# Second attention of an eight-core transformer kernel: the value products of the step before move between the two score halves of a step

### Which function is being tuned?

```python
def _L1_attn_ref(x, w_attn, w_proj, embk, embv):
    B, T, C = x.shape
    H = 16
    d = C // H
    qkv = x @ w_attn
    q, k, v = jnp.split(qkv, 3, axis=2)
    ...
    idx = jnp.arange(T)
    rel = jnp.tril(idx[:, None] - idx[None, :])
    rk = embk[rel]
    rv = embv[rel]
    scale = 1.0 / np.sqrt(d).astype(np.float32)
    att = jnp.einsum('bhtd,bhsd->bhts', q, k) * scale + jnp.einsum('bhtd,tsd->bhts', q, rk)
    causal = idx[None, :] <= idx[:, None]
    att = jnp.where(causal[None, None], att, -jnp.inf)
    att = jax.nn.softmax(att, axis=-1)
    y = jnp.einsum('bhts,bhsd->bhtd', att, v) + jnp.einsum('bhts,tsd->bhtd', att, rv)
    y = y.transpose(0, 2, 1, 3).reshape(B, T, C)
    return y @ w_proj
```

### What does the change do?

In step s TensorE issued: scores half 0, items, scores half 1, items, values of s - 1, items. Now it issues: scores half 0, items, values of s - 1, items, scores half 1, items. No instruction is added or taken away, no wait is changed, and the other engines keep their order.

```diff
             for s in range(len(steps)):
                 for at in range(3):
-                    if at < 2:
-                        scores(s, at)
+                    if at != 1:
+                        scores(s, at // 2)
                     elif s:
                         values(s - 1)
                     for item in at_step[s][at]:
```

### Where does the old version spend its time?

How to read it: one execution, slowest core, us unless ns; L and a number is a source line. 1 busy time by engine, 2 the same in 40 slices (tenths; PEclk the granted TensorE clock), 3 DMA queues, 4 the chain that set the end, 5 groups by cost and what they waited for, 6 DMA issues and landing times. The chain is left out here.

```text
span 1173.0 us, 17981 instructions; the slowest of 8 cores (1165.0 to 1173.0 us)
## 1 busy us (share of the span) xinstructions
PE 1077.6 (92%) x6530; PEld 399.8 (34%) x6530; DVE 879.3 (75%) x1281; ACT 818.4 (70%) x1571; POOL 166.9 (14%) x416
## 2 busy tenths in 40 slices
PE   7968999999999999999999999876899689989886
PEld 3421222222222222222222222234677235455452
DVE  5898888888898898898898889014788687766112
ACT  2425888888888888888888888863554168777754
POOL 4020300000000000000000000704787110000000
PEclk9987999999999999999999999997999669999987
DMA  7637000002000002000000000011035789997400
GB/s 212 167 117 213 19 1 15 14 1 68 15 1 14 15 1 68 15 4 11 15 14 2 1 2 1 1 48 29 1 94 152 220 262 254 261 268 235 140 1 18
DMA packets 69333, 87.72 MB, mean 75 GB/s; under 512 B 8087, under 2 KB 63607, under 8 KB 68472
## 3 DMA queue, kind: packets, MB, share of 16 engines
q1 hardware_dynamic: 68670, 86.02, 26.0%
q10 hardware_dynamic: 320, 0.53, 0.2%
q0 software_dynamic: 256, 0.03, 0.0%
HBM read 52.43 MB, written 33.82 MB: 74 GB/s over the span
## 5 line engine op out<-in xcount | busy, mean ns | idle before, releaser
L753 ACT ACTIVATE b_PT<-b_pST 128x512 f32<-128x512 f32 x1024 | 555.3, 601 | 118.9 <-PE b_pST L684 93.0
L769 DVE TENSOR_REDUCE b_MX<-b_pS 128x2 f32<-128x1024 f32 x256 | 302.2, 1221 | 37.8 <-PE b_pS L495 37.8
L769 DVE TENSOR_REDUCE MX_first<-b_pS 128x2 f32<-128x1024 f32 x232 | 273.7, 1221 | 33.3 <-PE b_pS L495 33.3
L694 PE MATMUL b_pO<-b_PT,VR 128*32 128x512 f32 x2048 | 272.9, 605 | 0.9 <-ACT b_PT L753 0.7
L684 PE MATMUL b_pST<-QS_first,KS_first 98*128 98x512 bf16 (+1 forms) x768 | 234.2, 387 | 0.9 <-ACT b_PT L753 0.9
L684 PEld LDWEIGHTS b_pST<-QS_first,KS_first 98*128 98x128 bf16 (+1 forms) x768 | 59.1, 97 | 237.5 <-ACT b_PT L753 171.7
L495 PE MATMUL b_pS<-KS_first,QS_first 64*128 64x512 bf16 x720 | 116.6, 393 | 9.4 <-DVE MX_first L769 5.0
L628 POOL CAST b_NHI<-b_NEG 128x16 bf16<-128x16 f32 x16 | 3.1, 196 | 594.9 <-DVE b_NEG L778 593.2
L684 PE MATMUL b_pST<-b_QS,KS_first 98*128 98x512 bf16 (+1 forms) x256 | 78.1, 385 | 4.0 <-ACT b_PT L753 3.8
L1159 ACT ACTIVATE f_PT<-f_pST 128x256 f32<-128x256 f32 (+1 forms) x112 | 53.1, 479 | 34.2 <-PE f_pST L1104 33.9
L694 PEld LDWEIGHTS b_pO<-b_PT,VR 128*32 128x32 f32 x2048 | 40.8, 108 | 105.8 <-issue 104.0
(11 more groups left out here) (243 smaller groups left out, 1268.5 us busy)
## 6 DMA issues: line engine op xcount, KB each, us to landing
f_REL<-PS SPq DMA_DIRECT2D x16, 512.0 KB, 9.7
QKS<-a_PARTS SPq DMA_DIRECT2D x16, 384.0 KB, 3.4
BD_first<-RS SPq DMA_DIRECT2D x8, 768.0 KB, 6.5
PS<-BD_first SPq DMA_DIRECT2D x8, 768.0 KB, 9.8
RS<-f_RB SPq DMA_DIRECT2D x12, 512.0 KB, 12.2
f_BD<-RS SPq DMA_DIRECT2D x8, 768.0 KB, 7.9
PS<-f_BD SPq DMA_DIRECT2D x8, 768.0 KB, 9.1
QS_first<-QKS SPq DMA_DIRECT2D x72, 64.0 KB, 2.0
```

What stands on the lines that cost most here:

```text
L694: ins = nc.tensor.matmul(pO[DP * h:DP * (h + 1), :], value_weights(VR, j, u // UNITS * QUAD + h), PT[s % PTS][:, h, :], start=(j == 0), st ...
L753: nc.scalar.activation(PT[s % PTS][:, h, :], pST[n % ST_BANKS][:, :], ACT.Exp).then_inc(st_taken, 1)
L769: nc.vector.tensor_reduce(max_part(MX[u % 2], t, p, chunk), pS[n % S_TILES][:, :, :], AX_X, ALU.max).then_inc(item_taken, 1)
```

### How long did it take before?

| | |
|---|---|
| time, median of 3 runs | 1174.25 us (1172.8 to 1252.19) |
| profiled execution: its own time / its span | 1174.93 us / 1173.0 us |
| TensorE (PE) matmul busy | 1077.6 us, 92% |
| VectorE (DVE) busy | 879.3 us, 75% |
| ScalarE (ACT) busy | 818.4 us, 70% |
| GpSimd (POOL) busy | 166.9 us, 14% |
| second attention, by the trace of the slowest core | about 954 to 1129 us |

### What was predicted before the run?

TensorE's order of work was taken to set the pace in the second attention. Losses of 10 us in the last unit and 10 in the other three, less 5 for idle time, gave 15 us more: 1189 us, range 1178 to 1200.

### Faster or slower?

The kernel now needs 2.2% more time.

The kernel with the change took 1200.3 us (median of 4 runs, 1199.53 to 1202.59) against 1174.72 us before: ratio 1.0217, 95% interval 1.0198 to 1.0236. It is 25.6 us slower; whether by more than 2% the interval leaves open. The profiled execution took 1199.85 us, with a span of 1197.8 us on its slowest core.

A forecast was written before the change was run, and what follows sets the result against it.

The forecast's parts named there:

- the 5 us taken off for idle time: Second attention: waits on VectorE and DMA, part of TensorE's 15.5 us idle, should swallow some 5 us of the losses.
- the loss in narrower steps with items: First three units: narrower steps with items lose 0 to 0.3 us each; with full-width steps, about 3.4 us per unit.
- The ring in full-width steps: Values, half 1, ScalarE's take of half 1, values: 3.0 us a turn against 2.21 before, plus 0.18 for an item inside.
- The last unit: Its 18 steps without items lose about 10 us: 0.75 in a full-width step, 0.4 to 0.6 in narrower ones.
- run on without its gap of 0.56 us: Second attention: earlier values let ScalarE skip its idle before its first half, paying back each wait; not slower, 1172 us.
- The time over 2% slower: Second attention: about 1202 us if narrow steps with items lose 0.4 us as well; chance of over 2% slower 0.16.
- Starving alone, as a rival: Follow-up's rival: half 1 behind the values starves ScalarE, 1.0 us idle per full-width step; older values change nothing, 1195 to 1203.

### Why was the prediction wrong?

It forecast 1189 us with a range of 1178 to 1200; the kernel took 1200.3, against 1174.7 before. The direction and the mechanism were right. The size was not: 14.3 us forecast above these 1174.7, 25.6 measured. Two terms failed, the 5 us taken off for idle time and the loss in narrower steps with items. (A unit is four heads, a step one key tile of it; items are work for later units, which the last unit lacks.)

**Main cause.** With the values between the two score halves a step becomes a ring without overlap: the values of the last step wait for ScalarE's take of half 1, half 1 of this step stands behind the values, ScalarE's next take stands behind half 1. In full-width steps with items one turn is 3.07 us, against a mean of 2.56 before ((2.67 + 2.23 + 2.77) / 3). And a kernel in such a ring has less slack to make good what holds ScalarE up from time to time. The second attention grew from 166.9 to 191.9 us, which is 25.0 of the 25.6 us, and the time for which TensorE stands idle for ScalarE from 5.8 to 26.4 us (median of the cores). The last three units, compared because the clock at the start of the first one differs from run to run, grew from 122.1 to 143.1. With values that are one step older, at the same place, they took 131.3, and with these moved behind both halves 125.0: 11.8 of the 21.0 us hang on the wait for the newest take, 6.3 on the place, and 2.9 are left, with the older values' own price in them. A low clock at the start of the last unit (10.2, 6.8, 3.4 and no us in after, the two variants and before) is part of these numbers.

**The ring in full-width steps: right.** The prediction put one turn at 3.0 us, and 0.18 for an item inside it. The trace after has 2.90 us without items and 3.07 with. Moving the item out of the ring gave 2.86 to 2.90 us again. With items the loss was forecast as 0.4 us a step and was 0.5, because the one step of 2.76 us on which the forecast went was longer than the mean of 2.56.

**The last unit: right in sum, by luck.** 10 us were forecast, 9.8 measured (35.9 to 45.7). But only 5.1 us come from the twelve steps in its middle, 0.43 a step, at the low end of the 0.4 to 0.75 that the prediction put on a step. 0.7 come from the last two. 4.0 us come from its first four, by two things that the prediction did not have, a longer pause and a low clock. There TensorE waits for ScalarE's last burst, four Exp of the band's probabilities. The burst can only begin when ScalarE has taken half 1 of the step before. Before the change TensorE still had the values to issue behind that half; now the half is the last thing ahead of the wait. Before the change, at that place (PE, then the burst on ACT):

```profile
1093.45 0.63 PE L1104 MATMUL f_pST<-ident,f_BD 128*128 128x128 f32 x4 [1.00 <-ACT f_BD L1148]
...
1091.18 2.12 ACT L1148 ACTIVATE f_BD<-f_BD,f_MR 128x384 f32<-128x384 f32 x4
```

And after it:

```profile
1106.44 0.66 PE L1104 MATMUL f_pST<-ident,f_BD 128*128 128x128 f32 x2 [3.22 <-ACT f_BD L1148]
1107.03 1.93 PE L1115 MATMUL f_pO<-f_PT,EVR 128*32 128x512 f32 x8
```

The windows of the slowest core after the change, the 10.2 us from 1104.7 on and the rest of the unit (busy us of PE, PEld, DVE, ACT and POOL, then the granted clock, the DMA share and GB/s):

```profile
1104.70:1114.90 10.20, 7.83 (x42) 3.79 (x42) 0.68 (x2) 4.29 (x11) 0.00 (x0) 0.50 0.66 188
1114.90:1149.90 35.00, 27.52 (x239) 13.56 (x238) 0.00 (x0) 23.92 (x48) 0.00 (x0) 1.00 0.19 63
```

TensorE stood still for 3.22 us up to 1106.44. In this pause, at 1104.7, the granted clock fell to 0.50, its lower level of 1.2 GHz, and stayed there for 10.2 us; eight value matmuls took 1.93 us in place of 1.07. It was low there for 3.4 to 10.2 us on all 8 cores after the change, and on one of 8 before. A core with 3.4 us of it had a fourth unit of 43.8 us, the cores with 10.2 us a median of 45.8. When one item of each step had been moved, which leaves the order in this unit as it is, one core had the same pause (3.1 us) and no low clock, and took 42.4 us there. So up to 3.4 us of the 9.8 are clock, and at full clock the ring and the pause cost some 6.5 (42.4 - 35.9). By the Trainium skill, "TensorE: Matmul & The Clock Gate", section "What's actually happening", the array runs at one of two rates, 1.2 or 2.4 GHz, by how busy it has been; the trace agrees, with 0.50 and 1.00 and nothing between.

**What the narrower steps with items lose: too small, one of the two steps that failed.** The prediction gave them 0 to 0.3 us each and each of the first three units 3.4 us, 10 in all. The three units grew by 4.8, 4.5 and 6.8 us, 16.1 in all. The ring itself reaches into narrow steps more than was thought: the fifth step of the second unit, 384 columns wide, went from 1.40 to 2.56 us. And the prediction knew nothing of the bursts, four Exp on ScalarE of 2.1 us in all between two steps, four times a unit. Before, one step behind a burst was taken in 1.65 us, as the scores of the next halves were ready; after the change it took 2.59. With each Exp cut to one column in both kernels, so that a burst takes some 0.85 us, the fifth step still went from 1.41 to 2.56 us, but the other one only from 2.44 to 2.59. With this cut the change cost 3.7 and 5.2 us in the second and third unit: about 2 more in the two than forecast is the ring, and 2.4 more the interplay with the long bursts. In the last three units together that interplay is 4.6 us (21.0 to 16.4), with a difference in low clock in the last of them (10.2 and 6.8 us) inside. The first unit can't be divided so, as its low clock was 14.1 us long in one of the two kernels with this cut and 8.8 in the other.

**Idle time of before as a cushion: the other step that failed.** The prediction took 5 us off, as waits on VectorE and DMA, which it took to be in TensorE's 15.5 us of idle time, should swallow part of the new waits. On most cores the cushion was far smaller. On the slowest core before, these waits were 7.8 us (5.6 and 2.2) and on that of after 1.5, but the median of the 8 cores went only from 3.1 to 1.5: some 1.6 us were given back. The largest part of the old idle time was waiting for ScalarE already (5.8 us, median), and that is what the change made longer. TensorE's idle time as a whole went from 15.5 to 30.5 us (stage less busy time on the slowest cores, 175 - 159.5 and 196.3 - 165.8). Of the forecast's 10 + 10 - 5 the last unit came out at 9.8; the first three came out at 16.1, with all that was swallowed already inside, where 10 - 5 had been forecast. That is the miss of 11 us: 6 more in these three units than the 10, and the 5 that were taken off.

**The other ways out that the prediction named.** ScalarE was to run on without its gap of 0.56 us and pay each wait back; in full-width steps its gap grew to 1.00 us instead. The time over 2% slower was to come from narrow steps with items that lose 0.4 us. In the second unit three steps of 384 columns did lose 0.5 each (7.40 to 8.92 us together), most of it behind the burst, and three of 256 columns nothing (6.24 to 6.34), so the time came near the 1202 us of that sentence only in part by its road.

**Starving alone, as a rival: partly right.** That half 1 comes too late for ScalarE, whatever the values wait for, would have left the loss as it was when the values were made a step older. It left 9.2 of the 21.0 us in the last three units. With the bursts shortened as well, that kernel's second unit was at 41.7 us, where the old order with short bursts has 41.5 and the changed order 45.2: in that unit the place costs only behind a long burst.

The Trainium skill, "Perfetto Trace Analysis", section "Optimization Strategy", reads a gap that repeats over a stretch, on the engine that should be saturated, as a possible sign of too few buffers. Here TensorE's values waited for ScalarE's take again and again, 22.5 us in 46 waits, and with the same buffers it was 2.0 us in 8 when the values were one step older: the order in which TensorE issues made this gap.

What stays open: how the time divides in the first unit, whose length moves with a DMA of the maxima's rows (3.2 us of wait in the kernel before with short probabilities) and with a low clock at its start; and what the bursts would cost if they were gone and not only shortened.

### What carries over to other kernels?

Between a producer's last instruction and the instruction of the same engine that needs another engine's answer to it, count what else is issued: that is all the cover there is. If the consumer stands ahead of the producer's next half, cost a step as a closed ring, producer, other engine, consumer, and compare the ring with the busier engine's work. Then look for whatever interrupts either engine now and then, and ask whether the order still lets the next steps run faster than the mean, since slack that is used up in every step makes nothing good. Take idle time off as a cushion only after reading what it waits for, and on every core: the slowest core had 7.8 us of such waits here and the median core 3.1.

### What did the runs show of the hardware?

In a single pause of TensorE, 3.22 us ahead of one transpose, the granted clock fell to 0.50 and stayed there for 10.2 us in a unit that was otherwise at 1.00. All 8 cores had a low stretch there, of 3.4 us on one, 6.8 on one and 10.2 on six. It does not follow from the pause alone: in the kernel with one item moved, one core paused for 3.1 us at the same place and stayed at 1.00, and its unit took 42.4 us against 45.8 on the core with 10.2 us of low clock. With a pause of 1.00 us at that place, before the change, seven of 8 cores stayed at 1.00 throughout the unit.
